# Next-batch projections in 256-column pieces, scores ahead of the row maxima after each rows turn, and six key copies moved later

## The edit

The "qk" projections of batches 1 to 3 are cut from four pieces of 512 columns to eight of 256, each with its own matmul, its own place in the ring and its own copy by ScalarE into one half of `rc`. The table moves the whole preparation of a batch: every "xt", "qk" and "v" of batches 2 and 3 gets an odd turn of its own that is 13, 25, 27 or 29 in its 32 turns; load, statistics, root and normalising shift to match, and batch 1 has a table of its own (`early`). `scores_ahead` also holds in the even turn behind a "rows" turn. For batch 0, 18 instead of 24 stack copies are issued two a turn at the start; the other six of the keys follow from turn 21 on, one a turn, ahead of the late query copies.

```diff
--- before.py
+++ after.py
@@ -46,7 +46,7 @@
 T_VALUES0, T_EXPERTS0, T_TAIL0 = (3, 5, 7, 9), (15, 17), 18
 T_LATE_HIGH, T_LATE_MIDDLE = (3, 9), (4, 11)
 T_FIRST_K1, T_FIRST_Q1 = 6, 13
-T_LATE_Q, T_LATE_QK = T_ROWS + 2, (1, 3)
+T_LATE_COPIES, T_LATE_QK = T_ROWS + 2, (1, 3)
 T_PV = LAG + 4
 T_OUT = LAG + 19
 Q_VALUES = LAG - 6
@@ -71,11 +71,12 @@
 
 def turn_of(work, b, n=0):
 
-    turns = {"load": (-96,), "stats": (-32, -31, -30, -29), "root": (-27,), "xn": (-25, -13), "xt": (-19, -11, 1, 7),
-             "qk": (-3, 13, 25, 55), "turned": (-2, 14, 26, 56), "rope": (2, 19, 39, 61), "split": (8, 28, 51, 71), "v": (45, 53, 57, 61), "stack": (76,)}
+    turns = {"load": (-90,), "stats": (-72, -70, -68, -66), "root": (-63,), "xn": (-57, -45), "xt": (-51, -39, -5, -3),
+             "qk": (-37, -35, -19, -7, 13, 25, 27, 29), "turned": (-34, -6, 26, 30), "rope": (-31, 1, 33, 43), "split": (-13, 7, 39, 51), "v": (45, 57, 59, 61), "stack": (76,)}
     early = {("load", 0): 0, ("stats", 0): 4, ("stats", 1): 5, ("stats", 2): 7, ("stats", 3): 8, ("root", 0): 17, ("xn", 0): 18, ("xn", 1): 21,
-             ("xt", 0): 23, ("xt", 1): 25, ("xt", 2): 29, ("xt", 3): 31, ("qk", 0): 27, ("turned", 0): 28, ("qk", 1): 33, ("turned", 1): 34,
-             ("rope", 0): 33, ("split", 0): 36, ("rope", 1): 39, ("split", 1): 42, ("qk", 2): 43, ("turned", 2): 44, ("rope", 2): 49, ("split", 2): 53}
+             ("xt", 0): 23, ("xt", 1): 25, ("xt", 2): 29, ("xt", 3): 31, ("qk", 0): 27, ("qk", 1): 33, ("qk", 2): 37, ("qk", 3): 39, ("qk", 4): 47, ("qk", 5): 49,
+             ("qk", 6): 53, ("qk", 7): 55, ("turned", 0): 34, ("turned", 1): 40, ("turned", 2): 50, ("turned", 3): 56, ("rope", 0): 37, ("split", 0): 41, ("rope", 1): 45,
+             ("split", 1): 48, ("rope", 2): 53, ("split", 2): 56, ("rope", 3): 60, ("split", 3): 64, ("v", 0): 57, ("v", 1): 59, ("v", 2): 61, ("v", 3): 63}
     if b == 1 and (work, n) in early:
         return early[work, n]
     return (b - 1) * BATCH_TURNS + turns[work][n]
@@ -127,8 +128,10 @@
             for n in range(4):
                 if t == turn_of("xt", b, n):
                     yield "xt", b, n
+            for n in range(8):
                 if t == turn_of("qk", b, n):
                     yield "qk", b, n
+            for n in range(4):
                 if t == turn_of("v", b, n):
                     yield "v", b, n
         g = quad_due(t, Q_PROJ)
@@ -336,6 +339,7 @@
 
 
         EACH = PAIR * len(Q_PARTS)
+        EARLY = EACH + EACH // 2
         FIRST_ORDER = LOAD_ORDER[EACH:2 * EACH] + LOAD_ORDER[:EACH] + LOAD_ORDER[2 * EACH:]
 
         def load_stack(eng, b, n):
@@ -444,7 +448,7 @@
                     for n in range(4):
                         if t == turn_of("turned", b, n):
                             qk = n % 2
-                            sp.wait_ge(s_sfree, S_AT["qk", b, n] + 1)
+                            sp.wait_ge(s_sfree, S_AT["qk", b, 2 * n + 1] + 1)
                             for j in range(PAIR):
                                 for low in range(2):
                                     to, of = [j * ROW_TILE + (low ^ side) * ROW_TILE // 2 for side in range(2)]
@@ -452,7 +456,7 @@
 
                 for b in range(B):
                     if b == 0:
-                        now = [2 * t, 2 * t + 1] if t < EACH else [2 * EACH + t - T_LATE_Q] if t >= T_LATE_Q else []
+                        now = [2 * t, 2 * t + 1] if t < EARLY // 2 else [EARLY + t - T_LATE_COPIES] if t >= T_LATE_COPIES else []
                     else:
                         now = [t - turn_of("stack", b)]
                     for at in now:
@@ -538,7 +542,7 @@
             def rotate(b, n):
                 f, qk = divmod(n, 2)
                 i, cols = (b - 1) * 4 + n, slice(f * HALF, (f + 1) * HALF)
-                pool.wait_ge(s_sfree, S_AT["qk", b, n] + 1)
+                pool.wait_ge(s_sfree, S_AT["qk", b, 2 * n + 1] + 1)
                 pool.wait_ge(s_turned[qk], 64 * ((b - 1) * 2 + f + 1))
                 for a, table in ((0, cos_t), (1, sin_t)):
                     nc.gpsimd.tensor_tensor(rc[:, qk, a, :], rc[:, qk, a, :], table[:, cols], ALU.mult).then_inc(s_prod, 1)
@@ -790,13 +794,15 @@
                     for n in range(4):
                         if t == turn_of("xt", b, n):
                             xt_copy(b, n, 2)
+                    for n in range(8):
                         if t == turn_of("qk", b, n):
-                            qk = n % 2
+                            qk, part = n // 2 % 2, n % 2
                             src = filled_with("qk", b, n)
-                            if b == 1 and n < 2:
+                            if b == 1 and n < 4:
                                 act.wait_ge(s_lo0, 2)
-                            need(act, s_lo, (b - 1) * 4 + n - 1)
-                            nc.scalar.activation(rc[:, qk, 0, :], src[:, 0:HALF], ACT.Identity, bias=b_qk[:, 0, qk:qk + 1]).then_inc(s_sfree, 1)
+                            need(act, s_lo, (b - 1) * 4 + n // 2 - 1)
+                            nc.scalar.activation(rc[:, qk, 0, part * HALF // 2:(part + 1) * HALF // 2], src[:, 0:HALF // 2], ACT.Identity, bias=b_qk[:, 0, qk:qk + 1]).then_inc(s_sfree, 1)
+                    for n in range(4):
                         if t == turn_of("v", b, n):
                             v_copy(b, n)
                 g = quad_due(t, Q_PROJ)
@@ -1099,7 +1105,10 @@
             def scores_ahead(t):
 
                 s = t - LAG
-                return s >= T_PV - LAG and s < UNITS and (s - T_PV + LAG) % 2 == 0 and S_AT["scores", s - 1] == S_AT["scores", s - 2] + 1
+                if not T_PV - LAG <= s < UNITS or (s - T_PV + LAG) % 2:
+                    return False
+                rows = due(t - 1, T_ROWS, TURNS, HALVES) is not None
+                return S_AT["scores", s - 1] == S_AT["scores", s - 2] + 1 + rows
 
             for t in range(END):
                 ahead = scores_ahead(t)
@@ -1145,11 +1154,13 @@
                     for n in range(4):
                         if t == turn_of("xt", b, n):
                             tokens_t(b, n, 2)
+                    for n in range(8):
                         if t == turn_of("qk", b, n):
-                            f, qk = divmod(n, 2)
-                            to = fill_s("qk", b, n)
-                            pe.wait_ge(s_sfree, S_AT["xt", b, 2 * f + 1] + 1)
-                            mm(to[:, 0:HALF], w_t[:, 2 * qk, :], xn_t[:, f * HALF:(f + 1) * HALF], start=True, stop=True).then_inc(s_sfull, 1)
+                            f, qk, part = n // 4, n // 2 % 2, n % 2
+                            to, quarter = fill_s("qk", b, n), 2 * f + part
+                            pe.wait_ge(s_sfree, S_AT["xt", b, quarter] + 1)
+                            mm(to[:, 0:HALF // 2], w_t[:, 2 * qk, :], xn_t[:, quarter * HALF // 2:(quarter + 1) * HALF // 2], start=True, stop=True).then_inc(s_sfull, 1)
+                    for n in range(4):
                         if t == turn_of("v", b, n):
                             values(b, n)
                 g = quad_due(t, Q_PROJ)
```

## The program it belongs to

```python
def attn(x, qkv_w, qkv_b, proj_w, proj_b):          # B, N, D = 4, 1024, 128; H, hd = 16, 8
    qkv = x @ qkv_w.T + qkv_b
    q, k, v = ...                                   # (B, H, N, hd) each
    q = q * cos + _rotate_half(q) * sin
    k = k * cos + _rotate_half(k) * sin
    attn = softmax(einsum('abhqd,abhkd->abhqk', q, k) * hd ** -0.5)
    out = einsum('abhqk,bhkd->abhqd', attn, v)
    return swapaxes(out, 1, 2).reshape(B, N, D) @ proj_w.T + proj_b

def ffn(x, gate_w, expert_w):                       # 8 experts
    chosen = argmax(einsum('bsh,eh->bse', x, gate_w), axis=-1)
    onehot = one_hot(chosen, 8)
    expert_out = einsum('bsh,efh->bsef', x, expert_w)
    return x + einsum('bsef,bse->bsf', expert_out, onehot)

x = x + attn(layernorm(x), ...)
x = x + ffn(layernorm(x), ...)
```

## Baseline

| what | before |
|---|---|
| median of 3 runs (lowest to highest) | 823.38 us (822.96 to 826.22) |
| profiled execution: time, span | 823.42 us, 821.6 us |
| busy: TensorE, VectorE, ScalarE, GpSimd | 763.2, 697.1, 599.2, 389.2 us |
| L960, VectorE's row maxima, x1024 | 638.3 us busy |
| L1213, TensorE, probabilities by values, x2048 | 273.6 us busy |
| L831, ScalarE, exp, x512 | 498.7 us busy |
| chain that ended last, by engine | TensorE 75%, VectorE 13%, ScalarE 4%, issue 4%, DMA 2% |

### Profiler output for the unedited kernel

One profiled execution on the slowest core, in us unless ns is written; L12 is line 12 of the kernel. 1 busy time (PEld: TensorE's weight loads), 2 busy tenths in 40 slices (PEclk: granted clock), 3 DMA queues, 4 the chain that ended last, 5 costly groups with the idle time before them and its releaser, 6 DMA issues.

```text
span 821.6 us, 14526 instructions
## 1 busy us (share of the span) xinstructions
PE 763.2 (93%) x4970; PEld 257.1 (31%) x4972; DVE 697.1 (85%) x1322; ACT 599.2 (73%) x797; POOL 389.2 (47%) x531
## 2 busy tenths in 40 slices
PE   6888999889999999989999999999999999999975
PEld 3221222223232333323332333323232323233334
DVE  3786889999989989999989989998999999999303
ACT  2423877768887878868887778887887888888861
POOL 6342744255567556355467556243524242424452
PEclk9865999999999999999999999999999999999997
DMA  4253202542201112552201011453101010100110
GB/s 111 41 65 56 53 25 40 63 93 31 60 21 51 44 41 44 64 94 39 60 21 46 23 41 40 61 99 41 54 1 48 8 45 12 33 24 28 35 40 13
DMA packets 49624, 37.18 MB, mean 45 GB/s; under 512 B 20632, under 2 KB 42912, under 8 KB 49552
## 3 DMA queue, kind: packets, MB, share of 16 engines
q1 hardware_dynamic: 48634, 35.77, 22.1%
q10 hardware_dynamic: 918, 0.49, 0.2%
HBM read 15.16 MB, written 2.40 MB: 21 GB/s over the span
## 4 chain that ended last, share of the span: by engine, by line
PE 75%; DVE 13%; ACT 4%; issue 4%; DMA 2%; POOL 1%; SPq 0%; another core or an unknown queue 0%; DVEq 0%; ACTq 0%; POOLq 0%
PE ps_o L1213 26%; PE ps_m L1078 19%; PE ps_s L1094 12%; DVE mx L960 10%; PE ps_s L1177 8%; ACT prob L831 3%; PE ps_s L1152 2%; DMA q_st<-ms_t 1%; PE ps_s L1160 1%; PE ps_m L1221 1%; PE ps_s L998 1%; ACT rc L799 1%; DMA den<-o_sb 1%; PE ps_s L990 1%; PE ps_m L1027 1%
## 5 line engine op out<-in xcount | busy, mean ns | idle before, releaser
L960 DVE TENSOR_REDUCE mx<-ps_m 128x1 f32<-128x512 f32 x1024 | 638.3, 682 | 55.8 <-PE ps_m L1078 55.1
L831 ACT ACTIVATE prob<-ps_s 128x1024 f32<-128x1024 f32 x512 | 498.7, 1022 | 42.3 <-PE ps_s L1094 33.8
L1213 PE MATMUL ps_o<-prob,v_ring 128*32 128x512 f32 x2048 | 273.6, 606 | 0.1
L1078 PE MATMUL ps_m<-k_st,q_st 48*128 48x512 bf16 x1024 | 234.7, 391 | 27.1 <-DVE mx L960 25.7
L1094 PE MATMUL ps_s<-q_st,k_st 51*128 51x512 bf16 x1024 | 204.6, 385 | 11.1 <-DMA q_st<-ms_t 4.9
L1078 PEld LDWEIGHTS ps_m<-k_st,q_st 48*128 48x128 bf16 x1024 | 68.2, 93 | 306.7 <-DVE mx L960 275.7
L664 POOL TENSOR_TENSOR zm<-z_t,oh_bc 128x1024 f32<-128x1024 f32 x30 | 86.7, 2926 | 19.0 <-DMA oh_bc<-max_rows 19.0
L1177 PE MATMUL ps_s<-ew_t,zm 128*128 128x128 f32 x480 | 86.4, 305 | 4.1 <-POOL zm L664 4.0
L817 ACT ACTIVATE e_sb<-ps_s 128x128 f32<-128x128 f32 x120 | 33.3, 278 | 74.2 <-PE ps_s L1177 72.7
L672 POOL TENSOR_TENSOR x<-x,e_sb 128x256 f32<-128x256 f32 x45 | 32.8, 728 | 113.8 <-ACT e_sb L817 111.4
L1094 PEld LDWEIGHTS ps_s<-q_st,k_st 51*128 51x128 bf16 x1024 | 50.7, 93 | 87.6 <-ACT prob L831 19.9
(11 more groups left out here) (131 smaller groups left out, 466.2 us busy)
## 6 DMA issues: line engine op xcount, KB each, us to landing
oh_bc<-max_rows SPq DMA_DIRECT2D x15, 512.0 KB, 3.8
q_st<-split_sb SPq DMA_DIRECT2D x96, 64.0 KB
k_st<-split_sb SPq DMA_DIRECT2D x48, 128.0 KB
rc<-rc SPq DMA_DIRECT2D x48, 64.0 KB, 2.0
xres<-in_L_attn_x SPq DMA_DIRECT2D x32, 64.0 KB, 2.3
out<-x SPq DMA_DIRECT2D x31, 64.0 KB, 2.1
a_raw<-o_sb SPq DMA_DIRECT2D x60, 32.0 KB
a_rden<-rden_t SPq DMA_DIRECT2D x15, 128.0 KB
```

Source lines behind the costliest of these rows:

```text
L831: nc.scalar.activation(prob[:, s % SLOTS, :, :].rearrange("p a q -> p (a q)"), src[:, :], ACT.Exp, scale=SCALE).then_inc(s_sfree, 1)
L960: nc.vector.tensor_reduce(mx[:, hq % 2, j, a, tile, half_k:half_k + 1], src[:, :], AX.X, ALU.max).then_inc(s_mfree, 1)
L1078: mm(to[:, :], q_st[rows, par, half, 2 * hg + a, tile * P:(tile + 1) * P], k_st[rows, par, 2 * hg + a, half_k * HALF:(half_k + 1) * HALF], ...
L1213: ins = mm(ps_o[i * CG:(i + 1) * CG, :], v_ring[:, g % 2, tile, i, :], prob[:, (v + i // 2) % SLOTS, i % 2, :], start=tile == 0, stop=tile ...
```

## Measured

The kernel now needs 1.4% less time.

| | before | after |
|---|---|---|
| median (lowest to highest) | 823.57 us (822.96 to 826.22, 4 runs) | 813.07 us (812.59 to 813.84, 4 runs) |
| ratio, 95% interval | | 0.9858 (0.9831 to 0.9885) |
| profiled execution, span | 821.6 us | 810.7 us |

The changed kernel is faster by 1.4%, some 11 us (10.5 by the medians, 10.8 by the profiled spans, 11.7 by the ratio). The forecast was 812 us; the sum came out, but only two of its five terms came near their size, one had the wrong sign, and a wait that nobody had forecast took back 3.5 us.

The account below looks back on a forecast made before the run. In the steady part TensorE and VectorE were taken to alternate as the bound. Gains of 5, 2, 4 and at most 1 us, less 1 lost, made 11 us won: 812 us, 803 to 821 in 8 cases of 10.

Parts of the forecast that it names:

- Key copies: Start: six key copies leaving it free the queue for first rows and ones, waits 4.9 and 4.3 us; 4 us won.
- Projections in halves: Twelve 512-column projections cut in two: half takes 0.54 us of TensorE, copy hides, pair 2.65 to 2.75; 5 us won.
- Doubled items: Steady part: taking the five doubled xt, qk and v items of a batch out of busy turns saves about 2 us.
- Scores ahead behind the rows: Pairs of turns with rows: 1 us won at most, because those pairs are VectorE's.
- Statistics: Preparation of a batch: statistics now fall in turns without slack of VectorE; 1 us lost.
- The way to the other side: Late key copies hold second quad's maxima some 6 us; statistics and pieces take back the rest: 829 us; slower given 0.07.

## Looking back

### Why the sum was right and its terms were not

A turn makes two tiles of scores for the row maximum and one unit of transposed scores; the starts of the value products, every second turn, divide the trace into pairs of turns that can be compared one by one. All times per pair below are such distances.

**The main cause.** The largest single part is the six key copies that were moved behind the first rows of maxima. With them back at the start and all else as changed, the kernel took 0.9928 of the time before instead of 0.9858, 5.8 us of the 11 (2.9 to 8.7; 4.6 by the medians); by its trace 4.4 us, 3.2 at the start and the rest in a later wait that grew longer. The other two parts are smaller by their middle values, 3.6 us for the table with the pieces and 2.6 us for the order of the scores, each alone in the old kernel, though the intervals overlap. The traces show why the copies count: a copy of 6 KB that the first scores wait for took 8.09 us to land behind twelve key copies; with six of them behind it the wait left the chain. From the issue of that copy to the first scores it took 9.2 us in the kernel before and in the changed one with the key copies put back, and 5.2 us in the changed kernel and in the old one with the key copies alone moved. The first value products started 4.3 us sooner, 3.2 us of it by the copies.

**Key copies, forecast 4 us.** Right in mechanism and near in size. The forecast named two waits, 4.9 us for the rows and 4.3 us for the ones; they are one stretch, told once by the matmul (3.8 of the 4.9) and once by its weight load (4.3), that ends at 70.2 us, so there were some 4 us to win there and not 9. What the forecast did not see is that the part alone, in the old kernel, brought only 2.1 us (some 1 us by its trace): the late copies delayed the rows of the next half (a landing of 3.93 us), and a later wait of TensorE was this time followed by a stretch at half clock. The new table of batch 1 makes its first split of the projections five turns later, which leaves the late copies more time; that this saved the gain is argued and not shown, and the two sizes, 2.1 us alone and 5.8 us within, lie only a little further apart than their intervals allow (0.0045, with about 0.0037 by the two together).

**Projections in halves, forecast 5 us.** Twice too large. The forecast took a half at 0.54 us of TensorE and thought its copy hidden; a half costs 0.63, its copy 473 ns and not half of 687, the weight load of the next scores waited for that copy in 22 of 24 pairs, and the pair takes 2.90 us and not 2.70, 0.41 over an empty one. Of these 0.2 us 0.09 are the matmul's; that the rest is the wait for the copy is read from the trace, and no run has it alone. A whole costs 1.05, so two halves save 0.23. With whole projections in the same free turns the pairs grew by 2.5 us over the kernel, and the time by 0.0044 (about 3.6 us, with 2.9 to either side).

**Doubled items, forecast 2 us.** The trace has them: a projection that shared its turn with the experts made a pair of 3.98 us, now 2.81, in two batches, 2.3 us; the token transposes and values that shared a turn cost 0.3 to 0.5 each. The items now stand in turns that were empty and cost 0.2 to 0.4 there, so this was not far off, but no run has it alone.

**Scores ahead behind the rows, forecast 1 us at most, "for those pairs are VectorE's".** Wrong step. The forecast took the bound of an empty pair for that of a pair with rows. That pair took 2.70 us, not VectorE's 2.49, and its chain runs through ScalarE's exp: the rows take a place in the ring of two banks, and the next scores wait for the exp. With both scores put ahead of the maxima TensorE is through 0.21 us sooner, 3.2 us in 15 such pairs. The edit alone took 2.6 us off (ratio 0.9968, 0.9952 to 0.9985).

**Statistics, forecast 1 us lost.** Wrong sign. Before, four groups of statistics stood in four turns in a row, two to a pair (chain of the kernel before, 340 to 445 us):

```profile
359.19 0.50 DVE bn L849 x2
...
359.91 1.22 DVE mx L960 x2
...
361.13 0.41 DVE bn L849 x2
...
361.81 1.17 DVE mx L960 x2
```

Two groups add about 1.4 us of VectorE to a pair, and those pairs took 3.93 and 3.69 us instead of 2.72 and 2.70. The new table has one group in a pair, in pairs most of which hold the values and would take 2.82 us for TensorE alone; they take 3.03 to 3.05, the last 3.35. By the pairs some 4.4 us went and 2.3 came, for two batches, so 2 us were won. The forecast looked at whether the turns were free and not at how many groups fell on one pair. No run has this alone.

**What nobody forecast: 3.5 us given back.** The new table issues four half-turned copies for the last batch while SyncE's queue works off the copies at the end of a half and the stack copies. With 24 copies instead of 20 ahead of it, the rows copy went out 4.8 us after it was ready, TensorE stood still, and the clock then fell to half. The four copies are the smaller share: with them the queue got to the rows 1.6 us later, counted from the first copy of that stretch, while TensorE needed the rows 2.7 us sooner, above all since two pairs ahead, rid of their doubled statistics, were 1.2 us shorter each. With the four copies eight turns later the wait went (5.03 and 4.14 us became 3.33 and 2.82), and a wait of 4 us came up behind the rotation instead; so it is shown that the wait goes with these copies, and it is not shown that the 3.5 us can be had.

**The way to the other side, 829 us.** The late key copies were to make the second quad's maxima wait some 6 us, and statistics and pieces to take back the rest. It did not come: in the changed kernel the six copies had been issued by 66.8 us, the second quad begins at 80.3, and no pair from there to turn 48 took more than 2.99 us. A mild form came with the later copies alone in the old kernel, where one pair, at turn 40, took 3.75 us instead of 2.49.

Together: 4 + 5 + 2 + 1 - 1 was forecast. Of the 10.9 us between the two traces up to the last value products, 4.3 are the start, some 2.5 the halves, 3.2 the rows, 2 the statistics, less the 3.5 given back. What is left, some 2.4, is the doubled items and all that was not taken apart, among it a wait near turn 224 that is 1.0 us shorter. Errors of 2 to 3.5 us in four places cancelled: that the sum came out was luck.

### What to carry to other kernels

Before a small copy that the next stage waits for, count what stands in its queue, both the bytes that are still moving and the copies that are still to be issued at about 0.6 us each; moving large copies behind it was the largest part here, 4.4 to 5.8 us within the whole change, though 1 to 2 us without the rest of it. Size a cut by two measured sizes, never by half: fixed costs made halves cost 59% and 69% of the whole. And when one engine gets faster, look at the queue that had just kept up with it: the gain shows up there as the next wait.

### What the runs showed of the hardware

The clock in the first 80 us differs from execution to execution, by enough to hide a small effect. The kernel before and the one with the scores ahead run the same instructions up to the first value products, and yet (granted clock is the third number from the end; before, then the other):

```profile
20.00:57.00 37.00, 31.56 (x92) 10.45 (x92) 30.54 (x63) 12.49 (x23) 13.11 (x14) 0.81 0.40 51
```
```profile
20.00:57.00 37.00, 31.60 (x83) 10.53 (x85) 27.64 (x56) 11.30 (x21) 12.65 (x12) 0.74 0.36 47
```

With 0.74 instead of 0.81 the first value products start at 80.53 instead of 77.72 us, 2.8 us later, as much as most parts of this change are worth; and the wait for the first rows, which the later key copies take away, was only 2.1 us there instead of 3.8. Pairs of turns behind that stretch, at full clock, agree to 0.02 us between runs where they hold the same work and wait for no copy, so small parts are better read there than in the total time.

A wait of TensorE in the steady part was sometimes followed by a stretch at 1.2 GHz and sometimes not: after 1.10 busy us of 3 the clock fell; around the wait for the denominators it stayed up in the kernel before (busy for 5.07 of 6 us) and fell in the one with the later key copies alone (4.63 of 6).
